# A softmax-and-solve stage with its units put in another order and unread matmuls added

### What does this kernel compute?

```python
# b=4 batches as the kernel takes them, s=1024, 16 heads of width 16
logits = jnp.einsum('bhqd,bhkd->bhqk', q, k) * scale
causal_mask = jnp.triu(jnp.full((s, s), -jnp.inf, dtype=logits.dtype), 1)
probs = jax.nn.softmax(logits + causal_mask, axis=-1)
L = jnp.eye(s, dtype=probs.dtype) - jnp.tril(probs, -1)
rhs = jnp.diagonal(probs, axis1=-2, axis2=-1)[..., None] * v
A = jax.scipy.linalg.solve_triangular(L, rhs, lower=True)
```

### What does the change do?

- Where block p + 2 is measured beside the chain of block p, its units of measure alternate with units of scores of block p + 1, where before all those scores but the last five came first.
- The task "leaves" becomes four tasks, one per 32 rows. Beside the first three blocks of a half they stand together, and beside later ones two units apart.
- The weighing of the values becomes a task of its own ("weigh"), written straight into the right side; the inverse is taken ahead of the gathered products; the positions of the chain in the list are set anew.
- Each unit of measure begins with up to three matmuls of 512 columns into its room whose results are overwritten unread (`keep_awake`): none for rows up to 256 wide, one up to 640, two up to 896, three for 1024.
- The buffers of past probabilities become three instead of two, the own probabilities are double, and a part of the first query loads goes to ScalarE's queue.

```diff
         units = measured(p) + [Task("log", p)]
         ahead = measured(p + 1)
-        units += ahead[:1] + [Task("turn_shift", p)] + ahead[1:4] + own(p) + ahead[4:5] + [Task("leaves", p)]
+        units += ahead[:1] + [Task("turn_shift", p)] + ahead[1:4] + own(p) + ahead[4:5]
+        units += [Task("leaves", p, 0), Task("leaves", p, 1), Task("leaves", p, 2), Task("leaves", p, 3)]
         return units + ahead[5:] + [Task("log", p + 1), Task("turn_shift", p + 1)]
 
     def fill(p):
...
         units, late = own(p + 1), scored(p + 1)
         if i + 2 < TPB:
             last = late[max(0, len(late) - 5):]
-            units += late[:len(late) - len(last)] + measured(p + 2)
-            return units + [Task("log", p + 2)] + last[:2] + [Task("turn_shift", p + 2)] + last[2:]
+            units += spread(measured(p + 2), late[:len(late) - len(last)])
+            return units + [Task("log", p + 2)] + last[:3] + [Task("turn_shift", p + 2)] + last[3:]
         return units + late
 
     def chain(p):
-        first = [Task("gather", p), Task("turn_u", p)] if p % TPB else [Task("start", p)]
-        rest = [Task("inverse", p), Task("leaf", p, 0)]
+        if p % TPB:
+            events = [Task("weigh", p), Task("inverse", p), Task("gather", p), Task("turn_u", p), Task("leaf", p, 0)]
+        else:
+            events = [Task("weigh", p), Task("inverse", p), Task("leaf", p, 0)]
         for q in range(3):
-            rest += [Task("partial", p, q), Task("leaf", p, q + 1)]
-        return first + rest
+            events += [Task("partial", p, q), Task("leaf", p, q + 1)]
+        return events
 
     plan = list(begin(0))
     for p in range(2 * TPB):
         units, events = fill(p), chain(p)
-        n, begun = len(units), len(events) - 8
-        at = [3, 5] if begun == 2 else [3]
-        at += [6, 6] + [6 + (n - 6) * k // 6 for k in range(1, 7)]
-        if n < 12:
+        n = len(units)
+        at = [1, 2, 3, 5, 6] if p % TPB else [3, 6, 6]
+        at += [6 + (n - 6) * k // 6 for k in range(1, 7)]
+        if n < 15:
             at = [0] * len(events)
         k = 0
         for m in range(n + 1):
...
                 k += 1
             if m < n:
                 plan.append(units[m])
-            if m == 7 and n >= 12 and p % TPB < TPB - 1:
-                plan.append(Task("leaves", p + 1))
+            if n >= 15 and p % TPB < TPB - 1:
+                gap = 0 if p % TPB < 3 else 2
+                plan += [Task("leaves", p + 1, q) for q in range(4) if m == 6 + gap * q]
         plan += events[k:]
 
     out, waiting, rooms = [], [], 0
...
-        probs = sb("probs", [P, 2, SEQ])
+        awake = sb("awake", [P, 512], BF16)
+        probs = sb("probs", [P, 3, SEQ])
...
+
+                def weigh_values(p):
                     dve.wait_ge(m["own_grown"], p + 1)
+                    at_least(dve, m["rows_done"], 4 * p)
                     v = a_half(p).rearrange("p (h d) -> p h d", d=HD)
-                    dve.tensor_tensor(rhs_v[:, p % 2], v, own_prob[:].unsqueeze(2).broadcast_to([P, HEADS2, HD]),
-                                      ALU.mult).then_inc(m["v_weighted"], 1)
-
-                def take_leaves(p):
+                    weights = own_prob[:, p % 2].unsqueeze(2).broadcast_to([P, HEADS2, HD])
+                    dve.tensor_tensor(rhs[:], v, weights, ALU.mult
+                                      ).then_inc(m["v_weighted" if p % NB else "rhs_ready"], 1)
+
+                def take_leaves(p, q):
+                    r = rows_of(q)
                     dve.wait_ge(m["expd"], LAST["own", p])
                     at_least(dve, m["leaf_step"], p * STEPS)
-                    for q in range(4):
-                        r = rows_of(q)
-                        last = dve.transpose(leaf[r].rearrange("p i j -> p (i j)"),
-                                             own_T[p % 2][r, :, r].rearrange("p h i -> p i h"))
-                    last.then_inc(m["leaves_in"], 1)
+                    dve.transpose(leaf[r].rearrange("p i j -> p (i j)"),
+                                  own_T[p % 2][r, :, r].rearrange("p h i -> p i h")).then_inc(m["leaves_in"], 1)
 
...
-                    at_least(act, m["multiplied"], PAST[t] - 2)
-                    act.activation(probs[:, PAST[t] % 2], room(t), ACT.Exp).then_inc(m["expd"], 1)
+                    at_least(act, m["multiplied"], PAST[t] - 3)
+                    act.activation(probs[:, PAST[t] % 3], room(t), ACT.Exp).then_inc(m["expd"], 1)
 
...
                     free(t)
+                    keep_awake(t, 3 * W // SEQ)
...
+                def keep_awake(t, n):
+
+                    for k in range(n):
+                        pe.matmul(room(t)[:, 512 * (k % 2):512 * (k % 2) + 512], awake[:, 0:P], awake[:],
+                                  start=True, stop=True)
+
```

More of the change, by code:

```diff
@@ L1049, in softmax_and_solve @@
         own_log = sb("own_log", [P, HEADS2])
-        own_prob = sb("own_prob", [P, HEADS2])
+        own_prob = sb("own_prob", [P, 2, HEADS2])
         leaf = sb("leaf", [P, LEAF, LEAF])
@@ L1054, in softmax_and_solve @@
         outer = sb("outer", [P, 256])
-        rhs_v = sb("rhs_v", [P, 2, HEADS2, HD])
         u_T = sb("u_T", [P, 8, P])
@@ L1123, in slot_of, with load_q @@
             return ps_p[c * LEAF:c * LEAF + HD, GROUP[p, g] % SLOTS, :]
+        src = k_source(parts)
+        def load_q(eng, p, b2):
+            half, i = p // NB, p % NB
+            for n in range(NSLOT):
+                eng.dma_start(q_blk[n * HD:(n + 1) * HD, p % 3, b2 * NH:(b2 + 1) * NH, :],
+                              src[SLOTS_Q[n], 0, half * 2 + b2][:, :, i * P:(i + 1) * P]
+                              ).then_inc(q_loaded[p % 3], 16)
         with nc.Block() as blk:
@@ L1127, in _ @@
             def _(sp):
[L1128 to L1136, removed]
                 def shift_rows(p):
@@ L1142, in shift_rows @@
                                      shift_parts[:, s]).then_inc(m["shift_in"], 16)
-                for p in range(3):
-                    load_q(p)
+                load_q(sp, 0, 0)
+                for p in (1, 2):
+                    for b2 in range(2):
+                        load_q(sp, p, b2)
                 shift_rows(0)
@@ L1150, in _ @@
                         sp.wait_ge(m["scored"], LAST["any", p])
-                        load_q(p + 3)
+                        for b2 in range(2):
+                            load_q(sp, p + 3, b2)
                     if p % NB + 2 < NB:
@@ L1170, in _ @@
                     pool.wait_ge(m["eye_step"], 2 * p + 2)
-                    pool.wait_ge(m["leaves_in"], p + 1)
+                    pool.wait_ge(m["leaves_in"], 4 * (p + 1))
                     for k in range(LEAF - 1):
@@ L1254, in first_side @@
                 def first_side(p):
[L1255 to L1265, removed]
+                    dve.wait_ge(m["v_weighted"], gathers(p))
+                    dve.wait_ge(m["u_turned"], gathers(p))
+                    for x in range(2):
+                        h = slice(x * NH, (x + 1) * NH)
+                        u = room(Task("gather", p))[:, 512 * x:512 * (x + 1)].rearrange(
+                            "p (h w) -> p h w", w=LEAF)[:, :, 0:HD]
+                        last = dve.tensor_tensor(rhs[:, h], u, rhs[:, h], ALU.add)
                     last.then_inc(m["rhs_ready"], 1)
@@ L1284, in _ @@
                 dve.tensor_copy(bias_b[:], const["causal_bias"]).then_inc(m["const_ready"], 1)
+                dve.memset(awake[:], 0.0).then_inc(m["const_ready"], 1)
                 dve.memset(ps_p[:].rearrange("p g q -> p (g q)"), 0.0).then_inc(m["const_ready"], 1)
@@ L1294, in _ @@
                     elif t.kind == "leaves":
-                        take_leaves(t.p)
+                        take_leaves(t.p, t.a)
                     elif t.kind == "inverse":
@@ L1301, in _ @@
                         add_past(t)
-                    elif t.kind in ("turn_u", "start"):
+                    elif t.kind == "weigh":
+                        weigh_values(t.p)
+                    elif t.kind == "turn_u":
                         first_side(t.p)
@@ L1310, in _ @@
             def _(act):
+                load_q(act, 0, 1)
                 measured = 0
@@ L1328, in own_probability @@
                     act.wait_ge(m["own_logged"], p + 1)
-                    at_least(act, m["v_weighted"], p)
-                    act.activation(own_prob[:], own_log[:], ACT.Exp).then_inc(m["own_grown"], 1)
+                    at_least(act, m["rows_done"], 4 * (p - 2) + 1)
+                    act.activation(own_prob[:, p % 2], own_log[:], ACT.Exp).then_inc(m["own_grown"], 1)
                 def own(t):
@@ L1335, in own @@
                     if t.p > 1:
-                        act.wait_ge(m["leaves_in"], t.p - 1)
+                        act.wait_ge(m["leaves_in"], 4 * (t.p - 1))
                     act.activation(own_T[t.p % 2][:, 8 * t.a:8 * t.a + 8, :].rearrange("p h q -> p (h q)"), room(t),
@@ L1428, in products @@
```

(4 more changed lines are left out.)

### What did one profiled run look like?

How to read it: one execution, slowest core, us unless ns; L and a number is a source line. 1 busy time by engine, 2 the same in 40 slices (tenths; PEclk the granted TensorE clock), 3 DMA queues, 4 the chain that set the end, 5 groups by cost and what they waited for, 6 DMA issues and landing times. The chain is left out here.

```text
span 2719.3 us, 51138 instructions
## 1 busy us (share of the span) xinstructions
PE 2134.6 (78%) x20792; PEld 1389.7 (51%) x20792; DVE 1413.2 (52%) x2978; ACT 1017.1 (37%) x1954; POOL 861.3 (32%) x1440
## 2 busy tenths in 40 slices
PE   6998789995644367887875467788887699999996
PEld 4666545553423245554544344554466466666664
DVE  5777633324545376667642476666744433333332
ACT  2222111111212446667754456667762122222220
POOL 2444401113322455434431556434432200000000
PEclk9999989997877555666776556666777799999998
DMA  2000010002276200010136110000002200000001
GB/s 85 2 1 1 1 35 0 0 0 105 68 111 104 20 14 14 14 14 2 14 50 69 14 14 14 14 14 2 2 3 69 74 0 1 0 0 0 0 0 62
DMA packets 92505, 68.59 MB, mean 25 GB/s; under 512 B 56483, under 2 KB 83619, under 8 KB 92163
## 3 DMA queue, kind: packets, MB, share of 16 engines
q1 hardware_dynamic: 88736, 59.08, 11.0%
q10 hardware_dynamic: 3555, 6.49, 1.7%
HBM read 43.99 MB, written 20.97 MB: 24 GB/s over the span
## 5 line engine op out<-in xcount | busy, mean ns | idle before, releaser
L1318 ACT ACTIVATE att_ps_s<-att_ps_s,att_neg_max 128x256 f32<-128x256 f32 (+7 forms) x512 | 365.8, 720 | 251.1 <-DVE att_neg_max L1189 250.6
L1387 PE MATMUL att_ps_s<-k_all,att_q_blk 96*128 96x512 bf16 (+3 forms) x768 | 302.3, 493 | 109.2 <-ACT att_ps_s L1318 86.2
L1189 DVE TENSOR_REDUCE att_neg_max<-att_ps_s 128x1 f32<-128x640 f32 (+7 forms) x352 | 346.1, 1026 | 60.0 <-PE att_ps_s L1390 57.5
L1175 POOL TENSOR_TENSOR att_outer<-att_leaf,att_inverse 128x31 f32<-128x31 f32 (+15 forms) x496 | 252.5, 509 | 280.0 <-DVE att_leaf L1226 242.3
L1179 POOL TENSOR_TENSOR att_inverse<-att_inverse,att_outer 128x31 f32<-128x31 f32 (+15 forms) x496 | 268.2, 541 | 38.9
L1841 PE MATMUL moe_ps_y<-moe_w,moe_hT 128*128 128x256 f32 x1152 | 262.1, 381 | 3.1 <-DVE moe_hT L1728 3.1
L1739 DVE SCALAR_TENSOR_TENSOR moe_acc<-moe_ps_y,moe_comb,moe_acc 128x256 f32<-128x256 f32 x256 | 106.2, 477 | 288.4 <-PE moe_ps_y L1841 288.4
L1841 PEld LDWEIGHTS moe_ps_y<-moe_w,moe_hT 128*128 128x128 f32 x1152 | 219.3, 191 | 64.7 <-issue 32.5
L1825 PE MATMUL moe_ps_h<-moe_xT,moe_w 128*128 128x512 f32 x512 | 233.0, 598 | 0.0
L1343 ACT ACTIVATE att_probs<-att_ps_s 128x1024 f32<-128x1024 f32 x168 | 170.9, 1026 | 147.0 <-PE att_ps_p L1428 86.8
L1415 PE MATMUL att_ps_s<-att_q_blk,k_all 99*128 99x128 bf16 x1792 | 176.5, 263 | 36.8 <-issue 11.9
(11 more groups left out here) (216 smaller groups left out, 3604.1 us busy)
## 6 DMA issues: line engine op xcount, KB each, us to landing
qk_parts<-rot_stage SPq DMA_DIRECT2D x8, 1536.0 KB, 5.9
att_q_blk<-qk_parts SPq DMA_DIRECT2D x192, 64.0 KB, 4.0
k_all<-qk_parts ACTq DMA_DIRECT2D x24, 256.0 KB, 22.6
k_all<-qk_parts SPq DMA_DIRECT2D x24, 256.0 KB, 11.4
x_rest<-x_sb SPq DMA_DIRECT2D x1, 4096.0 KB, 18.5
x_sb<-x_rest SPq DMA_DIRECT2D x8, 512.0 KB, 4.5
moe_w<-in_L_ffn_w SPq DMA_DIRECT2D x16, 256.0 KB, 5.0
out_x<-x_sb SPq DMA_DIRECT2D x4, 1024.0 KB, 8.4
```

What stands on the lines that cost most here:

```text
L1175: pool.tensor_tensor(t, leaf[:, k + 1:LEAF, k].unsqueeze(2).broadcast_to([P, below, w]), inverse[:, k, 0:w].unsqueeze(1).broadcast_to([P, ...
L1189: dve.tensor_reduce(neg_max[:, t.p % 2, t.a:t.a + n], room(t).rearrange("p (n w) -> p n w", n=n)[:, :, 0:W], AX, ALU.max, negate=True).the ...
L1318: last = act.activation(out, out, ACT.Exp, bias=neg_max[:, t.p % 2, h:h + 1], accum_out=total[:, t.p % 2, h:h + 1])
L1387: mm = pe.matmul(out[:, c:c + w], q_blk[0:KROWS, p % 3, h, :], k_all[0:KROWS, h, c:c + w], start=True, stop=not own)
```

### How fast was the old version?

| what | value |
|---|---|
| time, median of 3 runs | 2711.97 us (2709.02 to 2723.57) |
| profiled execution | 2721.11 us, span 2719.3 us, mean granted clock 0.799 |
| TensorE busy | 2134.6 us (78%) |
| VectorE busy | 1413.2 us (52%) |
| ScalarE busy | 1017.1 us (37%) |
| GpSimd busy | 861.3 us (32%) |

### What happened to the run time?

The kernel now needs 0.67% more time.

The kernel after the change took 2734.84 us (median of 8 runs, 2723.31 to 2743.31), the kernel before 2713.86 us beside it (8 runs). The ratio is 1.0067, with a 95% interval of 1.0052 to 1.0083, about 18 us slower. The profiled execution took 2733.28 us (span 2731.5 us) at a mean granted clock of 0.862, where the one of before had 0.799.

A forecast was written before the change was run, and what follows sets the result against it. TensorE at its lower clock was taken to bound the units of scores, VectorE and ScalarE those of maxima. Leaves -25, alternation -80 and unread products +20 us sum to -85 us, from 2711.97 to 2627 us, range 2530 to 2720 us.

The forecast's parts named there:

- 80 us of gain from the alternation: Causal softmax and triangular solve: mixing units of scores with units of maxima cuts a pair from 3.4 to 2.6 us, -80 us.
- The count of 104 units: Alternation term: by the plan, 104 units of scores fall between units of maxima.
- The price of a unit of scores: Alternation term: scores 1.03 us plus products 1.05 us, about 2.1 us, bound by TensorE at its lower clock level.
- The leaves: Four transposes block VectorE for 7.75 us; split, they give back 3 to 4 us in about half of 16 blocks, -25 us.
- The unread products: Wide units of maxima: 576 matmuls of 512 columns take 170 to 290 us of TensorE but lift the clock, +20 us net.
- The other side named in the prediction: Clock stays near 0.63, unread products cost about 0.5 us each, time about 2820 us; slower at all got 0.17.

### Why was the prediction wrong?

**The main cause.** The kernel became about 18 us slower (ratio 1.0067 to the kernel before, interval 1.0052 to 1.0083), where about 85 us of gain were forecast. What made it slower is the alternation of units of maxima with units of scores: with it undone and all else kept, the kernel took 2694.54 us, a ratio of 0.9908. The alternation brings maxima into the stretch in which VectorE transposes the leaves. Before, only scores ran there, and scores need nothing of VectorE but a short copy. VectorE takes its list in order, so a transpose of 1.91 us holds up a maximum whose scores are ready, and behind it ScalarE and the room (one of three buffers in PSUM) that TensorE wants. With the transposes shortened to an eighth (most of each leaf then stays zero), the kernel with the alternation and the one without it stood at 0.9712 and 0.9738, with overlapping intervals, so the cost of the alternation was gone. In the six stretches up to the logarithms of blocks 5, 6 and 7 of both halves, where the transposes stand two units apart, the kernel with the alternation fell from 529.9 to 494.6 us by the shortening, and the one without it did not fall (482.0 and 491.3 us).

The Trainium skill states the order on its page "PSUM — Partial Sum Buffer", section "Engine vs sequencer instructions": "ScalarE/VectorE/GpSimdE queues are strict FIFO." The trace agrees: the maximum of scores that were ready at 1224.07 us started at 1226.61 us, after the transpose that began at 1224.67 us.

**The step that failed: 80 us of gain from the alternation.** The prediction priced a pair of one unit of scores and one of maxima at 2.1 + 1.3 = 3.4 us apart and 2.6 us mixed. The alternation measured as a loss: 43 us beside the unread products, 27 to 33 us without them. Even with the transposes shortened in both orders, the alternated kernel was only 3 to 7 us faster, within noise, so no run showed a gain of its own near 80 us. The count of 104 units is a small matter: in the list as built 100 units of scores stand between two units of maxima, which takes 3 us from the term.

What the term left out is shown by the runs: it counted only the units, and VectorE does more there, above all four transposes of 1.91 us a block. Between the logarithms of blocks 5 and 6 ScalarE had 59.6 and 59.7 us of work and VectorE 56.8 and 56.2 us in the two orders, yet the stretch took 87.93 us in turn and 80.09 us apart.

The price of a unit of scores is a second fault, read from the trace and not tested by a run: 2.1 us holds at the lower clock level. The trace of the kernel before also has these units at the upper level:

```profile
1238.67 0.63 PE L1428 MATMUL att_ps_p<-att_probs,a_sb 128*16 128x128 f32 x16
1239.23 0.62 PE L1415 MATMUL att_ps_s<-att_q_blk,k_all 99*128 99x128 bf16 x8
1239.78 0.63 PE L1428 MATMUL att_ps_p<-att_probs,a_sb 128*16 128x128 f32 x16
```

From one product with the probabilities to the next it is 1.11 us, close to the 1.02 us that ScalarE takes for a unit, so at that level there was little left to fill. The prediction counted on the unread products to lift the clock and still took the gain of the alternation at the lower level.

**The leaves: right in direction, near in size as far as shown.** The prediction gave 25 us to the splitting of the four transposes. The change without the alternation and without the unread products took 2691.70 us against 2720.87 us, a gain of 29 us (32 by the ratio 0.9884). This run also has the third buffer of probabilities, the new order of the chain and the moved query loads, which no run took apart. Its trace fits the reason given: the six stretches in which the transposes now stand two units apart fell from 510.1 to 485.0 us, the eight up to the logarithms of blocks 1 to 4 of both halves, where they still stand together, went from 465.5 to 470.8 us, and TensorE's waits for the copy that had stood behind the four transposes fell from 40.3 to 11.6 us in all.

**The unread products: near, in part by luck.** The prediction gave them +20 us net. They cost 17 us in the whole change (a ratio of 1.0067 with them and 1.0004 without), but only 3 to 7 us with the alternation undone, and 5 to 7 us when added alone to the kernel before, so the size that was met belongs to one combination. Their busy time, 199.9 us, lies in the 170 to 290 us that were forecast. They lift the mean granted clock from 0.805 to 0.862 in the whole change, and the products of the maxima took 233.3 us with them and 286.3 us without. But they begin only when a room is free (83.0 us of TensorE's waits for ScalarE stand in front of them), so they don't fill that wait, and they lengthen each wide unit's round by themselves: in the trace of the kernel after, a pair of them begins at 1223.03 us in a free room and the unit's own products follow at 1223.47 us. The Trainium skill says on its page "TensorE: Matmul & The Clock Gate", section "What's actually happening", that the clock is set by how busy the engine has recently been. The runs agree in direction: between 860 and 2110 us the whole change had a granted clock of 0.78 and a TensorE busy for 914.20 us, and without the unread products 0.65 and 905.68 us. Why the unread products cost more beside the alternation than without it, no run separated.

**The other side named in the prediction** was a clock that stays near 0.63 and 2820 us. That didn't come: the clock rose, and the loss came from VectorE's order, which the prediction had not named.

### What carries over to other kernels?

Before two kinds of work are put in turn, list all that each in-order engine does in that stretch, also what seems small: a place that looks idle may be where another task hides. Here 57 us of VectorE's work in a stretch of 88 us was enough to lose 8 us, because its long instructions came at the moment when a short one was awaited. Price each term of a sum in the state that the other terms bring about, such as the clock. And a higher granted clock was no gain in itself here: with the unread products it was 0.862 and the kernel took 2734.84 us, without them 0.805 and 2718.45 us.

### What did the runs show of the hardware that was not expected?

The same 98 us of VectorE's time, 64 transposes shortened to an eighth, were worth 96 us of the kernel's time with the alternation and 46 us without it, at a VectorE that is busy for 52% of the span. A transpose of 32x1024 took 1.91 us and one of 32x128 took 0.386 us, so an eighth of the columns costs a fifth of the time. And 199.9 us of added matmuls cost 17 us in the whole change and 3 to 7 us, not clear of noise, with the alternation undone. There the granted clock was 0.874 with them and 0.800 without, and the times were 2694.54 and 2691.70 us; what the clock gave back and what the products took can't be told apart in these two runs.
